# Values as two scaled fp16 parts, keys and values projected with the weights standing, and a new order of steps in a one-core transformer layer

**Trace summary.** One profiled execution on the slowest core, in us unless ns is written; L12 is line 12 of the kernel. 1 busy time (PEld: TensorE's weight loads), 2 busy tenths in 40 slices (PEclk: granted clock), 3 DMA queues, 4 the chain that ended last, 5 costly groups with the idle time before them and its releaser, 6 DMA issues.

```text
span 1043.5 us, 22443 instructions
## 1 busy us (share of the span) xinstructions
PE 979.5 (94%) x7897; PEld 818.9 (78%) x7897; DVE 834.8 (80%) x1640; ACT 598.8 (57%) x1888; POOL 487.2 (47%) x701
## 2 busy tenths in 40 slices
...
GB/s 212 229 135 173 94 56 135 42 159 26 143 34 110 90 58 143 41 160 22 133 47 95 106 42 158 35 165 3 127 74 82 119 42 159 39 125 2 42 21 21
DMA packets 81185, 96.45 MB, mean 92 GB/s; under 512 B 10264, under 2 KB 61872, under 8 KB 76976
## 3 DMA queue, kind: packets, MB, share of 16 engines
...
## 4 chain that ended last, share of the span: by engine, by line
PE 89%; DVE 5%; ACT 2%; issue 2%; DMA 1%; POOL 0%; SPq 0%; DVEq 0%; POOLq 0%; ACTq 0%
PE down L720 17%; PE gu L706 16%; PE gu L707 15%; PE turned L672 7%; PE pair L629 6%; PE turned L642 5%; PE turned L556 3%; PE pair L608 3%; PE turned L558 3%; PE turned L557 3%; PE pair L609 3%; PE pair L610 3%; PE turned L592 2%; PE turned L576 1%; PE turned L692 1%
## 5 line engine op out<-in xcount | busy, mean ns | idle before, releaser
L1103 POOL TENSOR_TENSOR hid_lo<-mlp_tmp,hid_hi 128x256 fp32r<-128x256 f32 x192 | 150.0, 785 | 230.4 <-ACT hid_hi L828 229.9
L795 ACT ACTIVATE prob<-prob,top 128x128 f32<-128x128 f32 x512 | 198.1, 391 | 0.0
L1094 POOL TENSOR_TENSOR prob<-prob,recip 128x512 f32<-128x512 f32 x128 | 138.6, 1083 | 96.8 <-DVE recip L941 96.6
L706 PE MATMUL gu<-x1t_hi,gate_q 128*128 128x256 f16 x768 | 180.6, 275 | 1.7 <-DVE x1t_lo L987 1.3
L707 PE MATMUL gu<-x1t_lo,gate_q 128*128 128x256 f16 x768 | 179.4, 274 | 0.0
L706 PE MATMUL gu<-x1t_hi,up_q 128*128 128x256 f16 x768 | 179.2, 274 | 0.0
L707 PE MATMUL gu<-x1t_lo,up_q 128*128 128x256 f16 x768 | 178.8, 273 | 0.0
L720 PE MATMUL down<-down_q,hid_hi 128*128 128x512 f32 x384 | 163.2, 425 | 0.3 <-POOL hid_lo L1103 0.3
L720 PE MATMUL down<-down_q,hid_lo 128*128 128x512 f32 x384 | 151.0, 393 | 0.0
L802 ACT ACTIVATE pt<-turned 128x512 f16<-128x512 f32 x128 | 75.8, 592 | 114.7 <-PE turned L642 114.5
L822 ACT ACTIVATE mlp_tmp<-gu,half_g 128x256 f32<-128x256 f32 x192 | 90.2, 470 | 80.4 <-PE gu L707 80.4
...
## 6 DMA issues: line engine op xcount, KB each, us to landing
...
q_bounce<-q_parts SPq DMA_DIRECT2D x128, 128.0 KB, 2.0
...
```

Source lines behind the costliest of these rows:

```text
L706: nc.tensor.matmul(gu[:, i % 2, u, :], w[:, i, c, :], x1t_hi[:, c, :], start=(c == 0), stop=False)
L795: last = nc.scalar.activation(prob_of[a][:, h, :], prob_of[a][:, h, :], ACT.Exp, bias=top[:, h:h + 1], accum_out=total_of[a][:, h:h + 1])
L1094: nc.gpsimd.tensor_tensor(p4, p4, recip_of[a][:, HQ * r:HQ * r + HQ].unsqueeze(2) .broadcast_to([P, HQ, P]), ALU.mult).then_inc(normalised ...
L1103: nc.gpsimd.tensor_tensor(hid_lo[:, i % HID, :], hid_t[:, i % 2, :], hid_hi[:, i % HID, :].bitcast(F32), ALU.subtract).then_inc(hid_split[ ...
```

**Old kernel.**

| | before |
|---|---|
| profiled execution, its own time | 1045.32 us |
| span of its trace | 1043.5 us |
| busy: TensorE matmul (PE) / VectorE (DVE) | 979.5 us (94%) / 834.8 us (80%) |
| busy: ScalarE (ACT) / GpSimd (POOL) | 598.8 us (57%) / 487.2 us (47%) |
| share of PE in the chain that ended last | 89% |
| PE busy in 0 to 60, 60 to 120, 120 to 180 us | 26.86, 43.73, 56.40 us |
| PE busy in 180 to 960 us | all of it |
| PE busy in 1000 to 1044 us | 33.98 us |
| DVE busy in 440 to 505 us | 54.14 of 65 us |
| first matmul of PE starts at | 11.04 us, after the load of a feed-forward scale |

**Computes.**

```python
q = (x @ Wq).reshape(B, L, 16, 32).transpose(0, 2, 1, 3)
k = (x @ Wk).reshape(B, L, 1, 32).transpose(0, 2, 1, 3)
v = (x @ Wv).reshape(B, L, 1, 32).transpose(0, 2, 1, 3)
q, k = apply_rope(q, 16), apply_rope(k, 16)
allowed = (i - j >= 0) & (i - j < 128)
scores = jnp.einsum('bhqd,bkd->bhqk', q, k[:, 0]) * 32 ** -0.5 + where(allowed, 0, -1e9)
out = jnp.einsum('bhqk,bkd->bhqd', softmax(scores), v[:, 0])
x = layernorm(x + out.transpose(0, 2, 1, 3).reshape(B, L, 512) @ Wo + bo)
gate = silu((x @ fp8(gate_w)) * gate_scale)
up = (x @ fp8(up_w)) * up_scale
x = layernorm(x + ((gate * up) @ fp8(down_w)) * down_scale)
```

**Modification.** Values: the pair (values of the tile before, difference to this tile) is scaled by a power of two and split into two fp16 parts in place of three bf16 parts, so PV and PW have three partial products in place of five. The scale comes from a sum of absolute values by ScalarE, summed over the partitions by a small matmul in step KT, masked to its exponent and inverted by VectorE (new step VB); the scores of a group wait for it, since it lies in their PSUM bank. It is turned back when the output is read (O2, O3). GpSimd's ten small operations on the values become two.

Keys and values: the weight stands in the array and 256 tokens move; the result has features on partitions, is copied by ScalarE (KE) and transposed back (KX).

Queries: four stores per group to the bounce buffer in place of eight. Ramp: the transpose of the scales moves behind KV, five of the seven filler steps Z stay, at other places, and two (Z.0, Z.3) go; a first ScalarE operation runs ahead of the steps. The lists of all engines are new.

```diff
 ORDER "tensor"
-        U.7:3 WO.0:2 KT:1 DN.4:3 PT.1.0:2 G.8:3 U.8:3 PT.1.1:2 DN.5:3 G.9:3 PT.1.2:2 DN.6:3 U.9:3 PT.1.3:2 G.10:3
-        U.10:3 PV.1:2 PW.1:2 G.11:3 S.0.0:1 WO.1:2 S.0.1:1 U.11:3 DN.7:3 X1T.0:2 DN.8:3 S.0.2:1 DN.9:3 X1T.1:2 DN.10:3
...
+        U.7:3 WO.0:2 G.8:3 PT.1.0:2 DN.4:3 U.8:3 PT.1.1:2 G.9:3 U.9:3 PT.1.2:2 DN.5:3 DN.6:3 PT.1.3:2 G.10:3 U.10:3
+        PV.1:2 KT:1 PW.1:2 S.0.0:1 G.11:3 WO.1:2 S.0.1:1 U.11:3 X1T.0:2 DN.7:3 S.0.2:1 DN.8:3 DN.9:3 X1T.1:2 S.0.3:1
...
+        U.3:2 XT.1:0 G.4:2 U.4:2 S.1.2:1 DN.1:2 G.5:2 U.5:2 DN.2:2 PT.0.2:1 KV:0 S.1.3:1 G.6:2 KX:0 U.6:2 PT.0.3:1
+        Q.0:0 DN.3:2 Q.1:0 PV.0:1 PW.0:1 G.7:2
 TensorE
+                elif what == "SC":
+                    pe.wait_ge(scale_gu_in[0], 16 * 2)
+                    nc.tensor.transpose(gu[:, 0, 0, 0:2 * IC], scale_in, ident[0:2 * IC, 0:2 * IC]).then_inc(scales_t[0], 1)
 KV
+                    def low(c):
+                        nc.tensor.matmul(bank_d[0:2 * HD, 0:T], wkv[:, c, 0, :], xt_lo[:, c, :], start=False, stop=False)
+                    for c in range(DC):
+                        if c == DC - 1:
+                            low(c)
+                        last = nc.tensor.matmul(bank_d[:, 0:T], wkv[:, c, :, :].rearrange("p u n -> p (u n)"), xt_hi[:, c, :],
+                                                start=(c == 0), stop=(c == DC - 1))
+                        if c < DC - 1:
+                            low(c)
+                elif what == "KX":
+                    wait(pe, kvt_copied, g, 1)
                     for a in range(TILES):
-                        at = a * 4 * HD
-                        for c in range(DC):
-                            nc.tensor.matmul(bank_d[:, at:at + 4 * HD], xt_hi[:, c, a * P:(a + 1) * P],
-                                             wkv[:, c, :, :].rearrange("p u n -> p (u n)"), start=(c == 0), stop=False)
-                            last = nc.tensor.matmul(bank_d[:, at:at + 2 * HD], xt_lo[:, c, a * P:(a + 1) * P],
-                                                    wkv[:, c, 0, :], start=False, stop=(c == DC - 1))
+                        last = nc.tensor.transpose(bank_d[:, T + a * P:T + (a + 1) * P], kvt[:, a * P:(a + 1) * P], ident[:])
 KT
+                    wait(pe, v_summed, g, 1)
+                    nc.tensor.matmul(bank_a[:, TILES * P:TILES * P + 2], v_sum[:].broadcast_to([P, P]), v_weigh[:], start=True,
+                                     stop=True)
 S
                         wait(pe, kt_copied, g, 1)
+                        wait(pe, bits_done, g, 1)
 PV, PW
-                    terms = [(part, half) for half in range(2) for part in range(PARTS - half)]
+                    terms = [(v_hi, 0), (v_lo, 0), (v_hi, 1)]
 ScalarE
+                    nc.scalar.activation(v_pair[:].rearrange("p k a n -> p (k a) n"), v_f, ACT.Abs, scale=V_PART,
+                                         accum_out=v_sum[:]).then_inc(v_summed[0], 1)
+                elif what == "VH":
+                    wait(act, v_paired, g, 2)
+                    wait(act, scale_done, g, 1)
+                    wait(act, pv_done, g, 0)
+                    nc.scalar.activation(v_hi[:], v_pair[:], ACT.Copy, scale=v_scale[:, 0:1]).then_inc(v_hi_done[0], 1)
+                elif what == "KE":
+                    wait(act, kvt_full, g, 1)
+                    wait(act, kt_full, g, 0)
+                    nc.scalar.activation(kvt, bank_d[:, 0:T], ACT.Copy).then_inc(kvt_copied[0], 1)
...
-                    nc.scalar.activation(o_hi[:], bank_d, ACT.Copy, scale=1 / P_SCALE).then_inc(o_hi_done[0], 1)
+                    nc.scalar.activation(o_hi[:], bank_d, ACT.Copy, scale=v_bound[:, par, 1:2]).then_inc(o_hi_done[0], 1)
...
+            nc.scalar.activation(total_of[0][:, 0:1], eps[:], ACT.Copy)
             run(act, "scalar", step)
 VectorE
+                elif what == "VB":
+                    wait(dve, kt_copied, g, 1)
+                    nc.vector.tensor_scalar(v_bits[:], bank_a[:, TILES * P:TILES * P + 2].bitcast(I32), EXPONENT, None,
+                                            ALU.bitwise_and).then_inc(bits_done[0], 1)
+                    wait(dve, bits_done, g, 1)
+                    nc.vector.tensor_tensor(v_bound[:, par, :], v_bits[:].bitcast(F32), v_floor[:],
+                                            ALU.max).then_inc(bound_done[0], 1)
+                    wait(dve, bound_done, g, 1)
+                    nc.vector.reciprocal(v_scale[:], v_bound[:, par, 0:1]).then_inc(scale_done[0], 1)
+                elif what == "VL":
+                    wait(dve, v_hi_done, g, 1)
+                    nc.vector.scalar_tensor_tensor(out=v_lo[:], in0=v_pair[:], scalar=v_scale[:, 0:1], in1=v_hi[:], op0=ALU.mult,
+                                                   op1=ALU.subtract).then_inc(v_split[0], 1)
 GpSimd
-                    (ten small operations on v_parts, v_rest, vd, vd_parts, vd_rest)
+                    wait(pool, v_summed, g, 1)
+                    before = v_f[:, 1:3, :] if par else v_f[:, 3::-3, :]
+                    nc.gpsimd.tensor_copy(v_pair[:, 0, :, :], before).then_inc(v_paired[0], 1)
+                    nc.gpsimd.tensor_tensor(v_pair[:, 1, :, :], v_f[:, 2 * par:2 * par + 2, :], before,
+                                            ALU.subtract).then_inc(v_paired[0], 1)
 SyncE, park_q
-                for v in range(2):
-                    for a in range(TILES):
-                        sp.dma_start(q_bounce[a, v, 2 * half:2 * half + 2].rearrange("c e h n -> (e h) c n"),
-                                     q_parts[:, v, 2 * half:2 * half + 2, a * P:(a + 1) * P].bitcast(F32)).then_inc(parked[a][0], 16)
+                for a in range(TILES):
+                    sp.dma_start(q_bounce[a, half].rearrange("v c e h n -> (e h) (v c) n"),
+                                 q_parts[:, half, :, :, a * P:(a + 1) * P].rearrange("p v c n -> p (v c) n").bitcast(F32)
+                                 ).then_inc(parked[a][0], 16)
```

More of the change, by code:

```diff
@@ L55 @@
 QE = HD // 4
-PARTS = 3
+V_PART = 2.0 ** -8
+V_ROOM = 2.0 ** -13
+EXPONENT = 0x7F800000
 P_SCALE = 2.0 ** 15
@@ L91 @@
-        KV:2 S.1.3:1 PT.0.3:1 G.5:0 DN.2:0 Q.0:2 U.5:0 G.6:0 Q.1:2 PV.0:1 DN.3:0 PW.0:1 U.6:0 G.7:0
+        XT.0:0 XT.1:0 Q.0:0 Q.1:0 KV:0 SC:0 KX:0 KT:0 S.0.0:0 Z.6:0 S.0.1:0 S.0.2:0 PT.0.0:0 S.0.3:0 S.1.0:0 XT.0:1
+        S.1.1:0 PT.0.1:0 XT.1:1 S.1.2:0 Z.2:0 PT.0.2:0 S.1.3:0 PT.0.3:0 KV:1 Q.0:1 KX:1 PV.0:0 PW.0:0 Z.1:0 WO.0:0
+        KT:1 PT.1.0:0 Q.1:1 PT.1.1:0 Z.4:0 PT.1.2:0 Z.5:0 PT.1.3:0 PV.1:0 PW.1:0 WO.1:0 S.0.0:1 X1T.0:0 S.0.1:1
+        X1T.1:0 G.0:0 U.0:0 S.0.2:1 G.1:0 U.1:0 S.0.3:1 PT.0.0:1 G.2:0 S.1.0:1 U.2:0 PT.0.1:1 XT.0:2 DN.0:0 G.3:0
@@ L92 @@
+        S.1.1:1 U.3:0 G.4:0 XT.1:2 S.1.2:1 U.4:0  S.1.3:1 PT.0.2:1 KV:2 G.5:0 Q.0:2 PT.0.3:1 U.5:0 KX:2 Q.1:2
+        G.6:0 U.6:0 DN.1:0 PV.0:1 DN.2:0 PW.0:1 DN.3:0  G.7:0
     """,
     "scalar": """
-        SW.0:0 SW.1:0 XT.0:0 SW.2:0 W.0:0 W.1:0 XT.1:0 SW.3:0 QH.1:0 QH.0:0 W.2:0 W.3:0 SW.4:0 W.4:0 W.5:0 KH:0 W.6:0
-        KT:0 W.7:0 W.8:0 KV:0 S.0.0:0 W.9:0 W.10:0 S.0.1:0 E.0.0:0 S.0.2:0 E.0.1:0 PT.0.0:0 E.0.2:0 S.0.3:0 W.11:0
-        W.12:0 W.13:0 PT.0.1:0 S.1.0:0 E.0.3:0 S.1.1:0 XT.0:1 W.14:0 S.1.2:0 PT.0.2:0 E.1.0:0 S.1.3:0 XT.1:1 W.15:0
@@ L97 @@
[L97 to L101, removed]
@@ L102 @@
-        QH.0:2 KT:2 A1.7:0 W.33:0 PT.1.0:1 A1.8:0 W.34:0 B.6:0 PT.1.1:1 B.7:0 PT.1.2:1 W.35:0 B.8:0 PT.1.3:1 KV:2
-        A1.9:0 A1.10:0 B.9:0 O2.1:1 S.0.0:2
+        SW.0:0 XT.0:0 SW.1:0 SW.2:0 XT.1:0 W.0:0 SW.3:0 QH.0:0 QH.1:0 KE:0 W.1:0 W.2:0 W.3:0 W.4:0 SW.4:0 W.5:0 W.6:0
+        KV:0 W.7:0 KH:0 KT:0 S.0.0:0 S.0.1:0 E.0.0:0 S.0.2:0 W.8:0 PT.0.0:0 S.0.3:0 E.0.1:0 W.9:0 S.1.0:0 E.0.2:0
+        XT.0:1 W.10:0 S.1.1:0 E.0.3:0 PT.0.1:0 S.1.2:0 XT.1:1 PT.0.2:0 W.11:0 W.12:0 VH:0 S.1.3:0 E.1.0:0 PT.0.3:0
@@ new lines @@
+        W.13:0 KE:1 E.1.1:0 W.14:0 E.1.2:0 W.15:0 W.16:0 KV:1 O2.0:0 W.17:0 E.1.3:0 KH:1 W.18:0 W.19:0 QH.0:1 W.20:0
+        PT.1.0:0 W.21:0 PT.1.1:0 QH.1:1 PT.1.2:0 PT.1.3:0 O2.1:0 W.22:0 W.23:0 KT:1 S.0.0:1 X1T.0:0 VH:1 X1T.1:0
+        S.0.1:1 E.0.0:1 A1.0:0 S.0.2:1 E.0.1:1 A1.1:0 S.0.3:1 W.24:0 B.0:0 PT.0.0:1 S.1.0:1 XT.0:2 A1.2:0 E.0.2:1
+        S.1.1:1 W.25:0 PT.0.1:1 B.1:0 A1.3:0 XT.1:2 S.1.2:1 E.0.3:1 A1.4:0 S.1.3:1 PT.0.2:1 E.1.0:1 W.26:0 W.27:0
+        B.2:0 KE:2 W.28:0 E.1.1:1 PT.0.3:1 B.3:0 QH.1:2 W.29:0 A1.5:0 E.1.2:1 E.1.3:1 QH.0:2 O2.0:1 B.4:0 KH:2 W.30:0
@@ L104 @@
+        W.31:0 B.5:0 W.32:0 A1.6:0 A1.7:0 B.6:0 PT.1.0:1 W.33:0 W.34:0 B.7:0 PT.1.1:1 W.35:0 A1.8:0 PT.1.2:1 A1.9:0
+        KV:2 PT.1.3:1 KT:2 B.8:0 O2.1:1 A1.10:0 S.0.0:2 E.0.0:2 B.9:0 S.0.1:2
     """,
     "vector": """
-        SW.0:0 SW.1:0 XT.0:0 WE.0:0 WE.1:0 WA.0:0 SW.2:0 XT.1:0 SW.3:0 WA.1:0 WE.2:0 Q.0:0 WA.2:0 Q.1:0 IN:0 WE.3:0
-        WA.3:0 WE.4:0 WA.4:0 SW.4:0 WE.5:0 WE.6:0 KV:0 KH:0 WA.5:0 WE.7:0 WA.6:0 WE.8:0 WE.9:0 WA.7:0 WA.8:0 S.0.0:0
-        WA.9:0 S.0.1:0 R.0.0:0 WE.10:0 S.0.2:0 WE.11:0 WA.10:0 R.0.1:0 PT.0.0:0 WE.12:0 PM.0.0:0 S.0.3:0 WA.11:0
```

(105 more changed lines are left out.)

55 lines of the change are left out of this document (20 added, 35 removed).

**After the run.** The kernel now needs 1.5% less time.

The changed kernel took 1029.47 us (median of four, 1028.75 to 1030.49) against 1045.4 us: ratio 0.9847, 95% interval 0.983 to 0.9864. It is 16 us faster, where 36 us were forecast, and lies above the range of 999 to 1022 us.

A forecast was written before the change was run, and what follows sets the result against it. TensorE was taken to set the time between ramp and tail. Products 29, keys and values 7, new order minus 6 and ramp 6 gave 36 us, so about 1009 us, range 999 to 1022.

The forecast's parts named there:

- The direction: Whole kernel: faster with chance 0.95, within 0.2% with 0.02, slower with 0.03.
- the engine that bounds: Between ramp and tail, TensorE sets the time, busy all the time in 180 to 440 us, VectorE behind at 83%.
- The products: PV and PW: 24 matmuls in place of 40, 2.27 us to 1.36, 0.91 us less, 32 times: 29 us gained.
- Keys and values: KV with two transposes and the small sum over partitions: 0.4 us gained per group, 7 us over 16 groups.
- the sum that finds the scale: Small sum over partitions on TensorE, perhaps 0.15 us per group, taken off the gain of keys and values.
- the new place of KT: KT right ahead of PW and first scores; transposes, ScalarE copy and mask must end while PW covers only 0.68 us.
- The new order: Waits around PW and the first scores: about 0.4 us per group, 6 us lost in all.
- the room that VectorE's share of 83% seemed to leave: In the middle, VectorE gets about 0.6 us more per group, with room for it.
- The ramp: Start of the kernel: some 6 us gained, by fewer fillers (5.21 us on its chain) and an earlier first matmul.

**Why the forecast of 36 us was wrong.**

The main cause of what was measured: TensorE sets the time in the middle, and three partial products in place of five take work off it. That change alone, in the lists of steps of the kernel before (the old lists), made the kernel 23 us faster (1022.71 us). All the other new work, done in the old lists with the new steps placed by hand, added about 1 us to that (1021.65 us), which is within the uncertainty of the two (their middle distances, 57.75 and 57.50 us, would make 3 us). The new lists then gave 8 us back, which leaves the 16 us of the whole change (1029.47 us). The direction and the engine that bounds were forecast rightly; these steps of the sum were not.

**The products were to bring 29 us; alone they brought 23.** The forecast took matmuls by their rate, 40 at 2.27 us to 24 at 1.36 us, for both tiles of all 16 groups. In the first tile that held (1.41 us). In the second the shorter PV ends before VectorE's last mask is there, and PW waits: with the products alone the two steps fell from 4.55 to 3.20 us a group, 1.35 in place of 1.82. The whole change puts KT into that gap and gets 1.59.

**Keys and values, and the sum that finds the scale, were sized rightly; the new place of KT was not.** KV fell from 1.79 to 1.23 us with its transposes, 0.56, where 0.58 was forecast; with the tokens standing again the changed kernel took 9.6 us more (1039.75 us). In the old lists KT with the sum over partitions grew from 0.14 to 0.31 us a group, 0.17 where 0.15 was allowed. In the new lists KT stands between PV and PW, and there it took 0.37 us even without the sum and 0.59 us with it. So in the middle KV, its transposes and KT together gained 0.11 us a group in place of 0.43. The rest of the scale's price, VectorE's new step and the scores' wait for it, was not taken out by itself and stays open.

**The new order was to cost 6 us in the middle, by waits of 0.4 us a group ahead of PW and the first scores; the size was near, the place was not.** In the middle, all steps but PV, PW, KV, KX and KT took 0.47 us a group more. The first scores took 0.66 us for four, less than before (0.74). In their place WO's second tile began late, its first matmul taking 0.51 us in place of 0.23 while its weight load waited for VectorE's low part of the attention output (o_lo), and two blocks of scores took 0.57 us in place of 0.47, their weight loads beginning right behind late masks of VectorE: together 0.48 us in the group shown. So the room that VectorE's share of 83% seemed to leave was not there at these places. TensorE's busy time hides such waits (259.91 of 260 us). The same new work in the old lists had a distance of 57.50 in place of 57.97 us; the wait for o_lo is there too, that for the mask only once in ten groups, and the rest of that difference was not split up.

**The ramp was to give 6 us and gave 2.5.** The first matmul did come 2.9 us earlier, the filler's 5.2 us did leave the chain, and the first scores started 4.5 us earlier. But the forecast counted time off TensorE as time off the ramp. Without the filler ahead of them the first four scores took 1.21 us in place of 0.49, at a granted clock of 0.50 in 40 to 60 us (0.67 before); TensorE's waits for VectorE's masks on scores grew from 7.7 to 10.8 us; and the keys of the first group waited for VectorE as before (11.9 us in all in both kernels). With the new work in the old ramp list, filler and all, the second group came at 178.9 us: of the 2.5 us the new ramp list brought 0.6. What the clock and VectorE cost there, each by itself, stays open.

**The tail was not in the sum at all, and it cost 4.2 us by the two traces.** In the last group GpSimd's bias addition (952.83 us, 2.38 us long) ran while VectorE was due to mask the probabilities; the mask took 2.24 us in place of 0.68, TensorE, which had paused for 1.6 us just before, stood still for 1.9 us, and its granted clock then lay at half (1.2 GHz) for 6.8 us. With the addition held behind the masks, the tail distance fell from 55.2 to 50.9 us and the kernel took 1026.52 us, 3 us less. The kernel with the new lists alone (2.25 us for its longest mask there, tail 54.9 us) shows the same collision; before (0.95 us, 51.1 us) and with the products alone (0.95 us, 50.2 us) it is absent. It comes with a timing, not with the work. The Trainium skill, "SBUF — State Buffer", section "SBUF: two separate sides", says that VectorE operations with two SBUF inputs and GpSimd operations that read SBUF hold a shared port pair in turn, each for its whole length; the trace agrees, with 2.24 against 0.68 us. The ramp after has the same collision once more (a mask of 2.86 us at 133.08 us, beside an addition begun at 132.79); what it cost was not tested.

In numbers: 0.62 us a group short over 13 distances is 8 us, the ramp 3.5 us, the tail 4.2 us less 0.4 us behind it. The other 5.6 us are the gain that the sum had given, at 1.85 us each, to the three groups outside those distances, where it did not show. Together 21 us, the difference between the forecast 36 and the 14.8 us between the spans.
